# One-hots of four chunks by one VectorE comparison, and edge counts beside the sums

**Profiler page.** How to read it: one execution, slowest core, us unless ns; L and a number is a source line. 1 busy time by engine, 2 the same in 40 slices (tenths; PEclk the granted TensorE clock), 3 DMA queues, 4 the chain that set the end, 5 groups by cost and what they waited for, 6 DMA issues and landing times. The chain is left out here.

```text
span 13276.9 us, 156644 instructions
## 1 busy us (share of the span) xinstructions
PE 7572.6 (57%) x35154; PEld 5551.3 (42%) x35154; DVE 6568.7 (49%) x24798; ACT 5906.8 (44%) x15606; POOL 8115.5 (61%) x8534
## 2 busy tenths in 40 slices
PE   3343344433343336566667779677788865555555
PEld 3333333323333336566666665455555542222223
DVE  4555555545555555566666667333334353333333
ACT  3555555445555555444444446344444443333333
POOL 5666666566666664566666643666666646666665
PEclk8555555555555557899999989666766676666666
DMA  4111111121111114444444433222322331111112
GB/s 87 27 28 27 28 27 28 35 48 28 28 27 27 28 28 131 126 136 135 135 135 135 136 108 101 85 91 91 94 91 92 93 92 46 47 47 47 47 47 58
DMA packets 760296, 944.32 MB, mean 71 GB/s; under 512 B 265792, under 2 KB 549264, under 8 KB 744635
## 3 DMA queue, kind: packets, MB, share of 16 engines
q0 software_dynamic: 292336, 548.21, 17.0%
q1 hardware_dynamic: 467036, 386.09, 9.8%
HBM read 860.14 MB, written 88.72 MB: 71 GB/s over the span
## 5 line engine op out<-in xcount | busy, mean ns | idle before, releaser
L1247 POOL DMA_INDIRECT rows<-table,src_idx x3322 | 3135.9, 944 | 1728.0 <-issue 938.6
L1443 PE MATMUL window<-hot,rows 128*66 128x128 f32 x6656 | 1675.3, 425 | 1419.6 <-ACT hot L1418 714.7
L1247 POOL DMA_INDIRECT rows<-kv_rows,src_idx x1661 | 1570.1, 945 | 996.3 <-issue 392.4
L1247 POOL DMA_INDIRECT rows<-zs_rows,src_idx x1661 | 1567.1, 943 | 840.9 <-issue 475.2
L1247 POOL DMA_INDIRECT rows<-h_rows,src_idx x1661 | 1567.0, 943 | 816.7 <-issue 488.1
L1443 PEld LDWEIGHTS window<-hot,rows 128*66 128x66 f32 x6656 | 1288.0, 225 | 1569.0 <-ACT hot L1418 774.2
L1418 ACT ACTIVATE hot<-hot,weight,minus 128x128 f32<-128x128 f32 x3328 | 1369.8, 482 | 802.0 <-DVE rescale L1385 397.6
L1348 DVE SCALAR_TENSOR_TENSOR acc<-acc,rescale,window 66x128 f32 x3328 | 1130.7, 340 | 1150.9 <-remote 875.7
L1326 DVE SCALAR_TENSOR_TENSOR picked<-iota_ps,local,acc 128x128 f32<-128x128 f32 x3328 | 1138.5, 342 | 481.5 <-issue 418.0
L2480 PE MATMUL window<-hot,rows 128*128 128x128 f32 x3328 | 725.6, 346 | 1018.9 <-issue 878.7
L2450 DVE TENSOR_TENSOR acc<-acc,window 128x128 f32 x1664 | 479.2, 288 | 1616.1 <-remote 1304.8
(11 more groups left out here) (229 smaller groups left out, 14557.2 us busy)
## 6 DMA issues: line engine op xcount, KB each, us to landing
q_win<-q_rows SPq DMA_DIRECT2D x1664, 64.0 KB
start<-start_row SPq DMA_DIRECT2D x104, 1024.0 KB
rows<-table,src_idx POOLq DMA_INDIRECT x3322
rows<-kv_rows,src_idx POOLq DMA_INDIRECT x1661
rows<-zs_rows,src_idx POOLq DMA_INDIRECT x1661
rows<-h_rows,src_idx POOLq DMA_INDIRECT x1661
seg_start<-start_row SPq DMA_DIRECT2D x208, 64.0 KB
acc<-dst_row SPq DMA_DIRECT2D x10, 1250.0 KB, 6.0
```

The lines of the kernel that those rows point to most:

```text
L1247: pool.indirect_dma_start(out=self.rows[slot][:, k, :], out_offset=None, in_=table[:, :], in_offset=bass.IndirectOffsetOnAxis(ap=src_idx[: ...
L1443: last = nc.tensor.matmul(window[0:ROW1, j, k % QUAD, :], gathers.of(g - 1)[:, k, :], hot[j][:, k % QUAD, :], start=True, stop=True)
```

**Timings so far.**

| | us |
|---|---|
| device time, median of 3 | 11400.83 |
| span of the execution under the profiler | 13276.9 |
| PE busy | 7572.6 (57%) |
| DVE busy | 6568.7 (49%) |
| ACT busy | 5906.8 (44%) |
| POOL busy | 8115.5 (61%) |

**Reference program.**

```python
msgs = z[edge_dst] @ Wd + z[edge_src] @ Ws + edge_weight[:, None] * ww[None, :] + bm
agg = jax.ops.segment_max(msgs, edge_dst, num_segments=n)      # the max pass
...
gathered = x[edge_src]                                         # the mean pass
sums = jax.ops.segment_sum(gathered, edge_dst, num_segments=n)
counts = jax.ops.segment_sum(jnp.ones(edge_dst.shape, dtype=x.dtype), edge_dst, num_segments=n)
return sums / jnp.maximum(counts, 1.0)[:, None]
```

**Change tried.** In both passes one VectorE `tensor_tensor` with `is_equal` writes the one-hots of a quad, with `iota` and the local positions, both in SBUF, broadcast over the quad; ScalarE's five activations and the semaphore between them go. In the mean pass the positions of all chunks are loaded once, the count is multiplied with a matrix of ones into 128 partitions beside the window, and one addition over 128 x 2 x 128 elements replaces two. One memset covers all of `acc`.

```diff
-    def one_hots(act, out_, at, distance, quads):
-        for n in range(QUAD):
-            last = nc.scalar.activation(out_[:, n, :], iota, ACT.Abs, bias=at[:, n:n + 1], scale=-1.0)
-        last.then_inc(distance, 1)
-        act.wait_ge(distance, quads)
-        return nc.scalar.activation(out_[:], out_[:], ACT.Relu, bias=1.0, scale=-1.0)
+    def quad_one_hots(out_, at):
+        return nc.vector.tensor_tensor(out_, spread(iota, [0, QUAD], [1, P]), spread(at, [1, QUAD], [0, P]), ALU.is_equal)
...
     def edges_max():
...
                 @block.vector
                     def step(now, one_back, two_back, three_back, four_back, five_back):
+                        if two_back:
+                            g, slot, j = two_back
+                            if j == 0:
+                                dve.wait_ge(local_in[slot], (uses(g, slot) + 1) * 16)
+                            wait(dve, summed, (g - 1) * QUADS + (j + 1))
+                            quad_one_hots(hot[j][:], last_at[slot][:, j * QUAD:(j + 1) * QUAD]).then_inc(hot_ready, 1)
                         if now:
...
                 @block.scalar
                     def step(now, one_back, two_back, three_back, four_back, five_back):
-                        if two_back:
-                            g, slot, j = two_back
-                            if j == 0:
-                                act.wait_ge(local_in[slot], (uses(g, slot) + 1) * 16)
-                            wait(act, summed, (g - 1) * QUADS + (j + 1))
-                            one_hots(act, hot[j], last_at[slot][:, j * QUAD:(j + 1) * QUAD], distance, g * QUADS + (j + 1)).then_inc(hot_ready, 1)
...
     def edges_mean():
-            local = [sbuf(ctx, f"local{n}", [P, G]) for n in range(SLOTS)]
+            local = sbuf(ctx, "local", [P, NCH])
-            window = psum(ctx, "window", [C_IN, QUADS, QUAD, P])
-            count = psum(ctx, "count", [1, QUADS, QUAD, P])
+            window = psum(ctx, "window", [P, QUADS, 2, QUAD, P])
...
-                    groups_loop(sp, lambda g, slot: load_edges(sp, g, slot, local, dst_local, local_in, hot_ready))
+                    sp.dma_start(local[:], dst_local).then_inc(fixed_in, 16)
...
-                    nc.vector.memset(acc[:, 0, :], 0.0).then_inc(begun, 1)
-                    nc.vector.memset(acc[0:1, 1, :], 0.0).then_inc(begun, 1)
+                    nc.vector.memset(acc[:], 0.0).then_inc(begun, 1)
...
+                    def one_hot(g, j):
+                        wait(dve, summed, (g - 1) * QUADS + (j + 1))
+                        quad_one_hots(hot[j][:], local[:, g * G + j * QUAD:g * G + (j + 1) * QUAD]).then_inc(hot_ready, 1)
+
+                    def add(g, j, n, at):
+                        k = j * QUAD + n
+                        win = acc[:, :, ds(at, P)]
+                        wait(dve, added, g * G + k)
+                        nc.vector.tensor_tensor(win, win, window[:, j, :, n, :], ALU.add).then_inc(added, 1)
...
+                    BEHIND = 2
+                    for quad in range(NG * QUADS + BEHIND):
+                        if quad < NG * QUADS:
+                            one_hot(quad // QUADS, quad % QUADS)
+                        if quad >= BEHIND:
+                            adds((quad - BEHIND) // QUADS, (quad - BEHIND) % QUADS)
...
-                                nc.tensor.matmul(window[:, j, n, :], gathers.of(g)[:, j * QUAD + n, :], hot[j][:, n, :], start=True, stop=True)
-                            nc.tensor.matmul(count[:, j, :, :], ones[:, 0:1], hot[j][:], start=True, stop=True).then_inc(summed, 1)
+                                nc.tensor.matmul(window[:, j, 0, n, :], gathers.of(g)[:, j * QUAD + n, :], hot[j][:, n, :], start=True, stop=True)
+                            nc.tensor.matmul(window[:, j, 1, :, :], ones, hot[j][:], start=True, stop=True).then_inc(summed, 1)
```

More of the change, by code:

```diff
@@ L2091, in _ @@
                             turn_sum2(k - 1)
-    def load_edges(sp, g, slot, local, local_from, local_in, one_hots):
-        wait(sp, one_hots, (g - SLOTS + 1) * QUADS)
-        sp.dma_start(local[slot][:], local_from[:, ds(g * G, G)]).then_inc(local_in[slot], 16)
-    def one_hots(act, out_, at, distance, quads):
-        for n in range(QUAD):
-            last = nc.scalar.activation(out_[:, n, :], iota, ACT.Abs, bias=at[:, n:n + 1], scale=-1.0)
-        last.then_inc(distance, 1)
-        act.wait_ge(distance, quads)
-        return nc.scalar.activation(out_[:], out_[:], ACT.Relu, bias=1.0, scale=-1.0)
+    def quad_one_hots(out_, at):
+        return nc.vector.tensor_tensor(out_, spread(iota, [0, QUAD], [1, P]), spread(at, [1, QUAD], [0, P]), ALU.is_equal)
     def edges_max():
@@ L2125, in edges_max @@
             local_in, start_in = ([sem(ctx, f"{n}{m}") for m in range(SLOTS)] for n in ("local_in", "start_in"))
-            messages, scanned, turned_ready, max_ready, distance, hot_ready, summed, added = (
-                sem(ctx, n) for n in ("messages", "scanned", "turned_ready", "max_ready", "distance", "hot_ready", "summed", "added"))
+            messages, scanned, turned_ready, max_ready, hot_ready, summed, added = (
+                sem(ctx, n) for n in ("messages", "scanned", "turned_ready", "max_ready", "hot_ready", "summed", "added"))
             BACK = 5
@@ L2142, in body @@
                     def body(g, slot):
-                        load_edges(sp, g, slot, last_at, last_local, local_in, hot_ready)
+                        wait(sp, hot_ready, (g - SLOTS + 1) * QUADS)
+                        sp.dma_start(last_at[slot][:], last_local[:, ds(g * G, G)]).then_inc(local_in[slot], 16)
                         wait(sp, scanned, (g - SLOTS + 1) * QUADS)
@@ L2406, in edges_mean @@
             gathers = Gathers([sbuf(ctx, f"rows{n}", [P, G, C_IN]) for n in range(SLOTS)])
-            local = [sbuf(ctx, f"local{n}", [P, G]) for n in range(SLOTS)]
+            local = sbuf(ctx, "local", [P, NCH])
             base = sbuf(ctx, "base", [1, NCH], i32)
             hot = [sbuf(ctx, f"hot{j}", [P, QUAD, P]) for j in range(QUADS)]
-            window = psum(ctx, "window", [C_IN, QUADS, QUAD, P])
-            count = psum(ctx, "count", [1, QUADS, QUAD, P])
+            window = psum(ctx, "window", [P, QUADS, 2, QUAD, P])
             fixed_in = sem(ctx, "fixed_in")
-            local_in = [sem(ctx, f"local_in{m}") for m in range(SLOTS)]
-            distance, hot_ready, summed, added = (sem(ctx, n) for n in ("distance", "hot_ready", "summed", "added"))
+            hot_ready, summed, added = (sem(ctx, n) for n in ("hot_ready", "summed", "added"))
             with nc.Block() as block:
@@ L2436, in _, with adds @@
                 def _(dve):
-                    nc.vector.memset(acc[:, 0, :], 0.0).then_inc(begun, 1)
-                    nc.vector.memset(acc[0:1, 1, :], 0.0).then_inc(begun, 1)
-                    dve.wait_ge(begun, 2)
-                    dve.wait_ge(fixed_in, 16)
-                    def adds(g, slot, j):
+                    nc.vector.memset(acc[:], 0.0).then_inc(begun, 1)
+                    dve.wait_ge(begun, 1)
+                    dve.wait_ge(fixed_in, 32)
+                    def one_hot(g, j):
[6 more added lines that the diff above has]
+                        nc.vector.tensor_tensor(win, win, window[:, j, :, n, :], ALU.add).then_inc(added, 1)
+                    def adds(g, j):
                         at = load_bases(base, g * G + j * QUAD, QUAD, DVE_ONLY)
@@ L2445, in adds @@
                         for n in range(QUAD):
[L2446 to L2467, removed]
+                            add(g, j, n, at[n])
+                    BEHIND = 2
[4 more added lines that the diff above has]
+                            adds((quad - BEHIND) // QUADS, (quad - BEHIND) % QUADS)
                 @block.tensor
@@ L2476, in body @@
                             pe.wait_ge(hot_ready, g * QUADS + (j + 1))
-                            wait(pe, added, 2 * ((g - 1) * G + (j + 1) * QUAD))
+                            wait(pe, added, (g - 1) * G + (j + 1) * QUAD)
                             for n in range(QUAD):
-                                nc.tensor.matmul(window[:, j, n, :], gathers.of(g)[:, j * QUAD + n, :], hot[j][:, n, :], start=True, stop=True)
-                            nc.tensor.matmul(count[:, j, :, :], ones[:, 0:1], hot[j][:], start=True, stop=True).then_inc(summed, 1)
+                                nc.tensor.matmul(window[:, j, 0, n, :], gathers.of(g)[:, j * QUAD + n, :], hot[j][:, n, :], start=True, stop=True)
+                            nc.tensor.matmul(window[:, j, 1, :, :], ones, hot[j][:], start=True, stop=True).then_inc(summed, 1)
                     groups_loop(pe, body)
```

**Forecast.** GpSimd's queue of indirect gathers was taken to bound both passes, at least 4 x 1.25 = 5.0 us a quad. With nothing removed from or added to that path, the forecast was no change, 11410 us, range 11365 to 11550 us.

**After the run.** The kernel now needs 0.69% more time.

The changed kernel takes 11478.92 us, the median of four runs (11476.65 to 11479.78), against 11402.53 us for the kernel before on the same chip: a ratio of 1.0069 (95% interval 1.0055 to 1.0083), or 76 us more.

The account below looks back on a forecast made before the run.

Parts of the forecast that it names:

- The favoured case: Whole kernel: no change, 11410 us; chance 0.47 for a time within 0.2% of the kernel before.
- slower: Whole kernel: slower than the kernel before by over 0.2%; chance 0.37.
- the strongest on the other side: Both passes: two-SBUF-input comparison shuts out GpSimd's index read, delaying gathers by 155 us to 11555 us; slower overall had 0.37.
- GpSimd's gathers set both passes: Max and mean pass: GpSimd's indirect gathers set the time, 1.25 us each, at least 5.0 us a quad.
- the change adds nothing to the path of the gathers: Both passes: nothing removed from or added to the gathers' path, save some us at the ends of the passes.
- VectorE's rows beside the gathers read at most one large operand from SBUF: VectorE rows running beside gathers read at most one large operand in SBUF and the other from PSUM.
- The price of the slower case, 155 us: Both passes: 832 quads x 0.54 x 0.34 us average wait; partly hidden collisions would cost less.
- VectorE has room for the new work: VectorE works about 2.6 us of each 5.0 in the mean pass, under 4 in the max pass.
- Faster needs a stall of ScalarE on the path: Gathers' path: a gain needs a ScalarE stall there, which no row shows; faster by over 0.2% had 0.16.

Follow-up runs that it names:

- The first profile of the kernel before: Profile of the kernel before the change, no edit, stretched to a span of 13276.9 us against 11400.83 us timed.
- second profile of the kernel before: The kernel before profiled again in a later session, no edit, not stretched: span 11411.4 us, measured 11413.3 us.

**Why the prediction was right or wrong.**

The forecast favoured no change, 11410 us with a chance of 0.47, and gave 0.37 to slower; the 11478.92 us measured lie 69 us over it, within its range of 11365 to 11550 us. The favoured case did not happen. What happened is the case that the forecast named as the strongest on the other side: VectorE's new comparison, which makes the one-hots of four chunks (a quad) with both inputs in SBUF, keeps GpSimd's gathers waiting. It was priced at 155 us and cost half of that. That the time fell in the range is in part luck: the priced case itself, 11555 us, lies outside it.

- **GpSimd's gathers set both passes: held.** In an undisturbed profile of the kernel before a gather takes 944 ns and 0.30 us of issue follows it; 1661 of them make the 2074 us of each pass, and the waits for TensorE add nothing that shows. So relieving ScalarE of five activations a quad gave nothing back: with ScalarE relieved as in the change, and the comparison's iota read from PSUM, the kernel took 11414.08 us against 11412.35.
- **That the change adds nothing to the path of the gathers: this step failed.** The change adds nothing to GpSimd's instructions, but it makes some of them longer. A gather that begins while a comparison with two SBUF inputs runs is held until about the comparison's end. Gathers of the max pass grew from 944 to 972 ns on average and of the mean pass from 944 to 963, 45.4 + 30.3 = 75.7 us in sum against 76 us measured, while the idle time between the gathers stayed within 0.4 us. That is the main cause, and it is shown: with iota read from PSUM and the comparison otherwise as it is, as long (683 ns) and beside even more gathers, the gathers went back to 944 and 943 ns and the kernel to 11414.08 us, 1.0001 of the one before. With the max pass alone put back to ScalarE it took 11448.73 us, 36 us over the kernel before, all in the mean pass. With the one-hots of both passes back on ScalarE and the rest of the change kept, the counts and additions among it, it took 11412.25 us: the rest costs nothing that can be measured. That it is the read of the index column that waits is argued, not shown: the runs moved an input of the comparison and nothing of the gather.
- **That VectorE's rows beside the gathers read at most one large operand from SBUF: true of these two passes, but a row of the passes ahead of them was overlooked.** In the attention layers a VectorE scan over 128 columns reads `end` and `run_max`, both in SBUF. The first profile of the kernel before has 21 gathers of more than 1000 ns, and 20 of them began inside such a scan, as here (start us, duration us):

```profile
7365.98 0.41 DVE L1164 TENSOR_TENSOR_SCAN shift<-end,run_max 128x128 f32<-128x128 f32 x1
7366.02 1.12 POOL L1247 DMA_INDIRECT rows<-kv_rows,src_idx  x1 [1.86 <-PE window L1714]
```

So a trace at hand already spoke for the slower case.

- **The price of the slower case, 155 us, was mis-sized** (its product, 832 x 0.54 x 0.34, is 153). It took 832 x 0.54 = 449 gathers to begin inside a comparison, and 430 did. It took 0.34 us for the average wait, half of the 0.68 us of a comparison, and this was 0.18 us. None of it was hidden: the gathers grew by 75.7 us and the passes by 76.0. A gather is held for about 0.125 us less than what is left of the comparison: over the 340 gathers that began with more than 0.15 us of a comparison left, the excess was what was left less 0.124 to 0.130 us (10th to 90th percentile in either pass). Were the starts spread evenly over the comparison, that would leave 0.56 x 0.56 / 2 / 0.685 = 0.23 us, an estimate from these two figures; the rest of the gap lies mostly in where the starts fall: in the mean pass 117 of the 208 have less than 0.30 us of the comparison left, where an even spread would give 0.30 / 0.685 = 0.44 of them, 91.
- **VectorE has room for the new work: held, with one term too small.** The comparison was put at 0.68 us and took 0.685. The four wide additions of a quad were put at 1.9 us at most; each takes 422 ns, but each now waits for the one before, and the four last 2.08 us in the timeline. It costs nothing: VectorE still works under 3 us of each 5 us quad of the mean pass.
- **Faster needs a stall of ScalarE on the path: held**, there was none, as the 11414.08 us with ScalarE relieved show.

The Trainium skill's page "SBUF — State Buffer", section "Who interferes with whom", states that a VectorE instruction with two SBUF inputs contends with a GpSimd instruction that reads SBUF, and that one with a single SBUF input outside the 2-port modes does not. By that rule, if a gather counts as such a reader through its index column, the changed kernel slows its gathers and the one with iota in PSUM does not; the traces agree, 972 and 963 ns for the first and 944 and 943 ns for the second.

**What to carry to other kernels.**

Where GpSimd's gathers set the pace, a VectorE instruction is not free merely for lying beside them: look at where its inputs lie, and put one of two in PSUM if a bank can be had. Read the distribution of the gathers' own durations, not only their idle time: a median of 944 ns with a longest of 1460 shows a collision that no wait shows, and a longest of 1123 in another pass of the kernel before showed it ahead of the change. And work moved off an engine that the pace-setter never waits for brought nothing here.

**What the runs showed of the hardware.**

The hold is uneven. In the changed kernel a gather that begins 32 ns or more after a comparison is held for what is left of the comparison less about 0.125 us, up to 0.52 us. Whose the 0.125 us are stays open: beside the attention layers' scan over 128 columns, both of its inputs in SBUF, they are about 0.19 us (second profile of the kernel before), so they are not the gather's alone. The gather holds up a comparison for much less, although it goes on for 944 ns: the 17 comparisons of the changed kernel that took over 700 ns, 705 to 746 instead of 684, all began within 25 ns of a gather's start, before or after it; with iota in PSUM none took over 693. Ten of the 17 began 7 to 23 ns before the gather, and yet the gather took its usual 940 to 947 ns. And a gather already under way when the comparison began was not made longer, 944 ns. The same page of the Trainium skill, in its section "SBUF: two separate sides", states that whichever of the two starts first has the pair of ports for the whole instruction. The trace agrees for a comparison that began 32 ns or more ahead of the gather; it differs in those ten, and for the gather, which held a comparison for 62 ns at most, and the measurement decides.
